# Order of the Gelu, the row turns, the maxima split and the last elementwise part in a one-core attention and expert kernel

## What was changed

- The Gelu of a block, and the small Exp after it, stand behind the two exponentials of its slot and no longer ahead of them.
- The turned rows of a block go through bank 3, one to several slots earlier, and no longer through one of the three banks of the exponentials.
- The maxima are split in a high and a low part by VectorE in SBUF before they are turned; TensorE turns both at once, and ScalarE, no longer VectorE, copies them out of PSUM.
- The four steps of `hidden` go two in each of two slots.
- The reload of expert rows, its sum and its tanh take a batch every second slot and no longer every slot.
- `final` goes in slots 243 to 246, 250 to 252 and 254; before, it went in 243 to 249 and 254.
- Filler matmuls of TensorE change: 384 columns in the lead-in, two of 512 columns behind the last `hidden`, and in the last slots into bank 0.

```diff
-def hidden_at(k):
-    return block_at(k, 1)
+def hidden_at(k, f):
+    return block_at(k, 1 + f // 2)
...
+def rows_slot(n):
+
+    if n == 0:
+        return START[0]
+    return next(k for k in range(START[n] - 1, START[n - 1] + 1, -1) if k % 8 in (0, 6))
+
+
+def rows_at(k):
+    return next((n for n in range(BLOCKS) if k == rows_slot(n)), None)
...
 def final_at(k):
 
-    if k == max(FINAL + BATCH + 1, 8 * (UNITS - 1) + 6):
-        return BATCH - 1
-    return k - FINAL if 0 <= k - FINAL < BATCH - 1 else None
+    late = 8 * (UNITS - 1) + 2
+    slots = [FINAL + b for b in range(4)] + [late + b for b in range(3)] + [late + 4]
+    return slots.index(k) if k in slots else None
...
             def maxima_rows(u):
 
-                sp.wait_ge(small_free, SMALL["turned maxima", u] + 1)
-                for row, part in ((24, m_hi), (25, m_lo)):
-                    sp.dma_start(q_stack[row:P:32, u % 4, :].bitcast(F32), part[:].bitcast(F32)).then_inc(m_rows, 16)
+                sp.wait_ge(small_copied, COPIED["turned maxima", u])
+                for part in range(2):
+                    sp.dma_start(q_stack[24 + part:P:32, u % 4, :].bitcast(F32), m_turned[16 * part:16 * part + 16, :].bitcast(F32))\
+                      .then_inc(m_rows, 16)
...
-                if 0 <= k - RELOAD < BATCH:
-                    b = k - RELOAD
+                b, part = divmod(k - RELOAD, 2)
+                if 0 <= b < BATCH and part == 0:
                     sp.wait_ge(scalar_free, SCALAR["exp", 2 * k - 1] + 1)
...
@@ ScalarE
             def slot(k):
 
-                n = gelu_at(k)
-                if n is not None:
-                    act.wait_ge(vector_free, VECTOR["hidden", n, FT - 1] + 1)
-                    h = h_f32[:, n % 2].rearrange("p f s -> p (f s)")
-                    A.activation(h, h, ACT.Gelu).then_inc(gelu_ready, 1)
-                    A.activation(warm[:, 0:1], eps[:], ACT.Exp)
                 if has_pair(k):
...
+                u = unit_at(k, -4)
+                if u is not None:
+                    act.wait_ge(small_full, SMALL["turned maxima", u] + 1)
+                    if u >= 1:
+                        act.wait_ge(m_rows, 32 * u)
+                    A.copy(m_turned[:], ps[0:32, 3, 0:P]).then_inc(small_copied, 1)
+                n = gelu_at(k)
+                if n is not None:
+                    act.wait_ge(vector_free, VECTOR["hidden", n, FT - 1] + 1)
+                    h = h_f32[:, n % 2].rearrange("p f s -> p (f s)")
+                    A.activation(h, h, ACT.Gelu).then_inc(gelu_ready, 1)
+                    A.activation(warm[:, 0:1], eps[:], ACT.Exp)
...
-                n = block_at(k, 0)
+                n = rows_at(k)
                 if n is not None:
-                    act.wait_ge(scalar_full, SCALAR["rows", n] + 1)
+                    act.wait_ge(small_full, SMALL["rows", n] + 1)
                     if n >= 1:
                         act.wait_ge(vector_full, VECTOR["hidden", n - 1, FT - 1] + 1)
-                    A.copy(x_cols[:], ps[:, scalar_bank("rows", n), :]).then_inc(scalar_free, 1)
+                    A.copy(x_cols[:], ps[:, 3, :]).then_inc(small_copied, 1)
...
@@ VectorE
+            def split_maxima(u, part):
+
+                whole, hi, lo = neg_max[:, u % 2, :], m_split[:, u % 2, 0], m_split[:, u % 2, 1]
+                if part == 0:
+                    dve.wait_ge(vector_free, VECTOR["maxima", 16 * u + 15] + 1)
+                    if u >= 2:
+                        dve.wait_ge(small_full, SMALL["turned maxima", u - 2] + 1)
+                    V.tensor_copy(hi, whole).then_inc(m_hi_ready, 1)
+                else:
+                    dve.wait_ge(m_hi_ready, u + 1)
+                    V.tensor_tensor(lo, whole, hi.bitcast(F32), ALU.subtract).then_inc(m_lo_ready, 1)
...
-                u = unit_at(k, -4)
-                if u is not None:
-                    dve.wait_ge(small_full, SMALL["turned maxima", u] + 1)
-                    if u >= 1:
-                        dve.wait_ge(m_rows, 32 * u)
-                    V.tensor_copy(m_hi[:], ps[0:16, 3, 0:P]).then_inc(m_hi_ready, 1)
-                    dve.wait_ge(m_hi_ready, u + 1)
-                    V.tensor_tensor(m_lo[:], ps[0:16, 3, 0:P], m_hi[:].bitcast(F32), ALU.subtract).then_inc(small_free, 1)
+                        if split is not None:
+                            split_maxima(split, j - j0)
...
@@ TensorE
-            def keep_busy(k):
-
-                pe.wait_ge(small_free, sum(1 for item in SMALL if small_slot(*item) < k))
-                T.matmul(ps[:, 3, 0:HS], ident, consts[:, 0:HS], start=True, stop=True)
+            def keep_busy(k, columns):
+
+                if has_pair(k + LEAD):
+                    pe.wait_ge(*small_done([item for item in SMALL if small_slot(*item) < k][-1]))
+                    bank = 3
+                else:
+                    pe.wait_ge(vector_free, len(VECTOR))
+                    bank = 0
+                T.matmul(ps[:, bank, 0:columns], ident, consts[:, 0:columns], start=True, stop=True)
 
             def slot(k):
                 scores(k)
-                if -LEAD < k < 0:
+                if k < 0:
+                    idle_work(7, 3 * P)
+                elif k < 2:
                     idle_work(7, SEQ)
+                if k == START[BLOCKS] + 1:
+                    keep_busy(k, SEQ)
+                    keep_busy(k, SEQ)
                 if k > START[BLOCKS] + 5 and k % 2 == 1:
-                    keep_busy(k)
+                    keep_busy(k, HS)
...
-                n = hidden_at(k)
-                if n is not None:
-                    hidden(n, 0)
                 uc = sums_at(k)
-                if uc is not None:
-                    sums(*uc)
-                if n is not None:
-                    for f in range(1, FT):
+                for f in range(FT):
+                    n = hidden_at(k, f)
+                    if n is not None:
                         hidden(n, f)
+                    if f == 0 and uc is not None:
+                        sums(*uc)
```

More of the change, by code:

```diff
@@ L154, in rows_part_at @@
 def rows_part_at(k):
-    return next((n for n in range(BLOCKS) if k == load_slot(START[n] - 3)), None)
+    return next((n for n in range(BLOCKS) if k == rows_slot(n) - 4 - (rows_slot(n) - 6) % 4), None)
 def second_part_at(k):
@@ L184, in readers @@
             small["output", u] = len(small)
-        n = block_at(k, 0)
+        n = rows_at(k)
         if n is not None:
-            scalar["rows", n] = len(scalar)
-        n = hidden_at(k)
-        if n is not None:
-            for f in range(FT):
+            small["rows", n] = len(small)
+        for f in range(FT):
+            n = hidden_at(k, f)
+            if n is not None:
                 vector["hidden", n, f] = len(vector)
@@ L198 @@
 VECTOR, SMALL, SCALAR = readers()
+COPIED = {item: n + 1 for n, item in enumerate(i for i in SMALL if i[0] in ("turned maxima", "rows"))}
+FREED = {item: n + 1 for n, item in enumerate(i for i in SMALL if i[0] in ("output", "result"))}
+EARLIER = dict(zip(list(SMALL)[1:], SMALL))
 def small_slot(kind, *of):
@@ L206, in small_slot @@
         return 8 * of[0] + 10
+    if kind == "rows":
+        return rows_slot(*of)
     return next(k for k in range(-LEAD, LAST) if result_at(k) == of)
@@ L278, in build @@
         neg_max = sb("neg_max", [P, 2, 16])
-        m_hi = sb("m_hi", [16, P], F32R)
-        m_lo = sb("m_lo", [16, P], F32R)
+        m_split = sb("m_split", [P, 2, 2, 16], F32R)
+        m_turned = sb("m_turned", [32, P], F32R)
         probs = sb("probs", [P, 8, SEQ])
@@ L356, in build, with small_done @@
         vector_full, vector_free = sem("vector_full"), sem("vector_free")
-        small_full, small_free = sem("small_full"), sem("small_free")
+        small_full, small_free, small_copied = sem("small_full"), sem("small_free"), sem("small_copied")
         scalar_full, scalar_free = sem("scalar_full"), sem("scalar_free")
-        m_hi_ready, m_rows = sem("m_hi_ready"), sem("m_rows")
+        m_hi_ready, m_lo_ready, m_rows = sem("m_hi_ready"), sem("m_lo_ready"), sem("m_rows")
+        def small_done(item):
+            return (small_copied, COPIED[item]) if item in COPIED else (small_free, FREED[item])
         v_ready = sem("v_ready")
@@ L469, in second_part @@
                 if n >= 2:
-                    sp.wait_ge(small_free, SMALL["result", n - 2, 3] + 1)
+                    sp.wait_ge(small_free, FREED["result", n - 2, 3])
                 for h in range(2):
@@ L593, in result_rows @@
             def result_rows(n):
-                pool.wait_ge(small_free, SMALL["result", n, 3] + 1)
+                pool.wait_ge(small_free, FREED["result", n, 3])
                 pool.tensor_copy(y_ids[:, n % 2, :], x_rows[:, n % 4, :, TOKEN]).then_inc(y_ids_ready, 1)
@@ L610, in slot @@
                 if u is not None and u < UNITS - 1:
-                    pool.wait_ge(small_free, SMALL["output", u] + 1)
```

(45 more changed lines are left out.)

## The program it belongs to

```python
xn = layernorm(x)
# attention with memory: 16 query heads of 8, 8 key heads, 512 keys
scores = einsum('bsnd,btnd->bnst', q4, k4) * scale
a_dot  = einsum('bnst,btnd->bsnd', softmax(scores), v4)
a_mem  = (elu(q) @ memory) / (elu(q) @ memory_norm)
s = a_dot * (1 - w) + a_mem * w
# mixture of 8 experts, the best 2 of each token
h1 = gelu(einsum('bth,efh->btef', xn, w1) + b1)
expert_outputs = einsum('btef,ehf->bteh', h1, w2) + b2
mixed = sum over the 2 best experts of weight * expert_outputs
out = x + s * silu(mixed)
```

## Where the time went without the edit

| | us |
|---|---|
| median of 3 runs (lowest, highest) | 617.87 (615.04, 618.63) |
| profiled execution, its own time | 616.73 |
| its span in the trace | 614.9 |
| TensorE (PE) busy | 537.8, 87% |
| VectorE (DVE) busy | 499.3, 81% |
| ScalarE (ACT) busy | 430.7, 70% |
| table loads of ScalarE at L702 and L703, 20 each | 25.7 and 25.7, 1283 ns each |
| mean granted TensorE clock | 0.974 of full |

### One profiled run, no edit

The page is one execution under the profiler, slowest core; times in us unless marked ns, Lnnn a source line. Parts: engine busy times, 40 slices in busy tenths (PEclk is TensorE's granted clock), DMA queues, the critical chain, the costliest instruction groups (busy, mean ns, idle before and its releaser), DMA issues.

```text
span 614.9 us, 11229 instructions
## 1 busy us (share of the span) xinstructions
PE 537.8 (87%) x3548; PEld 278.9 (45%) x3548; DVE 499.3 (81%) x1080; ACT 430.7 (70%) x723; POOL 210.7 (34%) x271
## 2 busy tenths in 40 slices
PE   1798897777999899999999989999999997879976
PEld 1744422233545455554555545555455553423322
DVE  5688989988888788888888888888888887667991
ACT  4446317767788678887778868788777887657863
POOL 6427777720033303333033330333313333234000
PEclk9899999999999899999999999999999999888997
DMA  9908852233453321544344432253345421073040
GB/s 249 303 17 241 240 166 76 85 98 116 102 140 109 98 70 55 150 116 123 100 140 128 115 89 74 74 155 106 111 112 127 140 77 41 25 194 110 2 114 25
DMA packets 69801, 70.87 MB, mean 115 GB/s; under 512 B 15984, under 2 KB 49008, under 8 KB 69744
## 3 DMA queue, kind: packets, MB, share of 16 engines
q1 hardware_dynamic: 65136, 60.65, 36.0%
q0 software_dynamic: 4608, 9.51, 4.8%
HBM read 45.85 MB, written 23.74 MB: 113 GB/s over the span
## 4 chain that ended last, share of the span: by engine, by line
PE 57%; ACT 15%; DVE 14%; issue 8%; DMA 2%; SPq 2%; POOL 0%; DVEq 0%
PE ps L1138 15%; PE ps L1076 15%; PE ps L1126 11%; DVE neg_max L899 6%; PE ps L1115 4%; ACT probs L710 4%; ACT L703 3%; ACT L702 3%; PE ps L1096 3%; ACT h_f L702 3%; PE ps L1021 2%; PE ps L1104 2%; ACT x_cols L723 1%; PE ps L987 1%; DMA x_rows<-x_slots 1%
## 5 line engine op out<-in xcount | busy, mean ns | idle before, releaser
L710 ACT ACTIVATE probs<-ps 128x512 f32<-128x512 f32 x512 | 278.3, 597 | 140.9 <-PE ps L1082 140.6
L899 DVE TENSOR_REDUCE neg_max<-ps 128x1 f32<-128x512 f32 x512 | 329.3, 685 | 47.6 <-PE ps L1076 35.5
L1076 PE MATMUL ps<-k_rot,q_stack 32*128 32x512 f32 x512 | 129.6, 499 | 37.2 <-DVE neg_max L899 21.2
L1138 PE MATMUL ps<-probs,v_pair 128*32 128x512 f32 x1024 | 140.5, 621 | 0.5 <-ACT probs L710 0.5
L1082 PE MATMUL ps<-q_stack,k_rot 32*128 32x512 f32 x512 | 130.5, 505 | 0.4
L1076 PEld LDWEIGHTS ps<-k_rot,q_stack 32*128 32x128 f32 x512 | 49.6, 183 | 160.9 <-DVE neg_max L899 106.8
L1126 PE MATMUL ps<-scratch,h_f 128*128 128x128 f32 x640 | 92.3, 287 | 0.5
L604 POOL DMA_INDIRECT y_tokens<-y_rows,y_ids x80 | 78.2, 977 | 33.2 <-issue 32.5
L1126 PEld LDWEIGHTS ps<-scratch,h_f 128*128 128x128 f32 x640 | 77.9, 192 | 20.5 <-issue 12.4
L923 DVE TENSOR_TENSOR h_f<-ps,bias 128x512 f32<-128x512 f32 x80 | 55.1, 688 | 30.9 <-PE ps L1115 30.9
L1115 PE MATMUL ps<-x_cols,scratch 128*128 128x256 f32 x320 | 79.4, 391 | 0.0
(11 more groups left out here) (108 smaller groups left out, 418.8 us busy)
## 6 DMA issues: line engine op xcount, KB each, us to landing
scratch<-in_w_experts SPq DMA_DIRECT2D x80, 256.0 KB, 3.0
x_slots<-pads SPq DMA_DIRECT2D x20, 260.0 KB, 6.4
x_rows<-x_slots SPq DMA_DIRECT2D x20, 260.0 KB, 3.2
q_stack<-q_rows SPq DMA_DIRECT2D x128, 36.0 KB
b_rows<-in_b_experts SPq DMA_DIRECT2D x40, 64.0 KB, 3.5
xs<-in_x SPq DMA_DIRECT2D x8, 256.0 KB, 5.0
q_rows<-q_split SPq DMA_DIRECT2D x8, 256.0 KB, 4.4
k_rows<-k_split SPq DMA_DIRECT2D x8, 256.0 KB, 4.4
```

The lines of the kernel that those rows point to most:

```text
L710: A.activation(probs[:, t % 8, :], ps[:, scalar_bank("exp", t), :], ACT.Exp, scale=SCALE)\
L899: V.tensor_reduce(neg_max[:, u % 2, 4 * j + c:4 * j + c + 1], ps[:, vector_bank("maxima", t), :], AX.X, ALU.max, negate=True).then_inc(vec ...
L1076: T.matmul(ps[:, vector_bank("maxima", 2 * i + j - j0), :], q_stack[r, u % 4, P * c:P * (c + 1)], k_rot[r, u // 2 % 3, :], start=True, sto ...
L1138: ins = T.matmul(ps[32 * j:32 * j + 32, 7, :], v_pair[:, u // 2 % 2, c, VW * j:VW * j + 32], probs[:, 4 * (c % 2) + j, :], start=(c == 0), ...
```

## Expected

TensorE was taken as close to the bound from 160 to 515 us, busy 94.5 of 100 us. Gains of 10 + 2 + 2 + 5 less 1 made 18 us, so about 600 us, range 589 to 610.

## On the chip

Slower: a run takes 1.0% more time than it did.

| | before | after |
|---|---|---|
| median of 14 runs each (us) | 618.09 | 624.08 |
| ratio after / before, 95% interval | | 1.0103 (1.0077 to 1.0129) |
| profiled execution: its own time, its span (us) | 616.73, 614.9 | 622.51, 620.7 |
| mean granted TensorE clock | 0.974 | 0.987 |

The account below looks back on a forecast made before the run.

Parts of the forecast that it names:

- What TensorE idles comes mostly from the chain through the Gelu; 0.5 us in each of 20 blocks will go: 10 us.: In the blocks: copying rows elsewhere and exponentials ahead of the Gelu save 0.5 of roughly 1 us idling each, 10 us.
- ScalarE's copies and a fuller small bank cost 1 us.: Cost set against the gains: ScalarE's 32 new copies and a fuller small bank, 1 us.
- It ends slower if the small bank's users make TensorE wait for a ScalarE copy behind two exponentials.: Slower case: 0.8 us in each of some 50 turns, 40 us against 18, about 640 us; chance of slower 0.06.
- About 2 us behind the last block, 2 at the reload, 5 near the end.: Behind the last block: last Gelu's hole 2 us; half reload rate and earlier split 2; four final parts ahead, 5.
- The reason given for the end: Near the end: seven final parts keep VectorE from an output TensorE waits for; with four ahead about 5 us go.

## Looking back

### Why the prediction was wrong

The prediction was 600 us, 18 us faster. The kernel became 6 us slower (624.08 beside 618.09, ratio 1.0103). **The main cause is the turned rows in bank 3.** With the rows alone put back into their old slot and bank, the kernel took 609.97 us, 14 us less than the change. Most of it is one wait: in 13 of 20 blocks ScalarE copies the value sums ahead of the rows, the rows hold bank 3 meanwhile, and TensorE's next `result` waits for the bank, 7.6 us in 10 waits. With just these two copies swapped the kernel took 615.03 us. (Below, 16 blocks are those of slots 47 to 191, timed in one profiled execution of each kernel.)

This is TensorE in the kernel before around a Gelu that ran from 290.19 to 292.10 us (start us, length us, engine, line, operation, output and inputs, and in brackets the idle time ahead and what ended it). L1115 are the hidden steps, L1138 the value sums, L1076 the next scores:

```profile
288.99 1.13 PE L1115 MATMUL ps<-x_cols,scratch 128*128 128x256 f32 x4
290.05 1.07 PE L1138 MATMUL ps<-probs,v_pair 128*32 128x512 f32 x8
291.04 2.86 PE L1115 MATMUL ps<-x_cols,scratch 128*128 128x256 f32 x12
294.25 0.50 PE L1076 MATMUL ps<-k_rot,q_stack 32*128 32x512 f32 x2 [0.35 <-ACT probs L710]
```

Point by point:

- *What TensorE idles comes mostly from the chain through the Gelu; 0.5 us in each of 20 blocks will go: 10 us.* This step failed. The Gelu did lie on the chain of waits, but while it ran TensorE had four hidden steps and the value sums to do. Around the Gelu shown above it was without work for 0.35 us. The gaps between TensorE's records in 16 blocks show 1.06 us of idling a block before, and only 0.22 of it, in 11 waits, ended with exponentials; the rest ended with the maxima (0.27), with readers of bank 3 (0.23) and, in three waits, with a load of rows (0.29). By this reading 0.22 us a block, 4 us in all, was the most that this move could give. With the rows and the hidden steps put back, but the Gelu still behind the exponentials, the 16 blocks took 309.8 us, and 308.9 before: no gain of the 8 us that 0.5 in each would make. The block was also mis-sized: 17.6 us is one of 8 slots, and the mean of 16 blocks is 19.3.
- *ScalarE's copies and a fuller small bank cost 1 us.* This was the second failed step, and the larger one: the rows cost 11.6 us in 16 blocks (322.0 us with them in bank 3, 310.5 with them back). The number of copies was counted, but not what stands ahead of each in ScalarE's order, nor who needs the bank next.
- *It ends slower if the small bank's users make TensorE wait for a ScalarE copy behind two exponentials.* The sentence against the forecast named nearly the mechanism that came. It put 0.8 us on 50 turns; the records of the change show 10 such waits of 0.76 us on average (7.6 us). But the copy stood behind that of the value sums and not behind the exponentials: ahead of one of these waits ScalarE was idle for 0.65 us, until the value sums were done. As only the rows are turned into bank 3 and copied behind another copy, the count could have been read off the schedule.
- *About 2 us behind the last block, 2 at the reload, 5 near the end.* These 9 us held in sum, in part by luck. Behind the last block 16.9 us became 15.4 (slots 209 to 215); that goes with the Gelu's place, since with the rows put back and the Gelu ahead again this stretch took 16.9. At the reload 16.2 became 13.8 (215 to 224); its rate and the earlier split were not tried apart. From slot 240 on 36.4 became 29.2. Between, slots 224 to 240 gave back 1.5, but this stretch took between 27.3 and 33.0 us in the edits of the change, with mean clocks of 1.00 and 0.74. The reason given for the end failed: with the final parts put back in a row the end took 30.3 us, so the spread gives about 1 us, and not the 5. The other 6 fit a filler matmul that had waited 3.9 us in bank 3 and now writes bank 0, which was not tried alone.

Three things stay open. With the rows copied first, the 16 blocks still take 3.3 us more than with the rows back. The slot to which the rows move is 0.65 to 0.78 us longer, and the slot that they leave only 0.38 to 0.49 shorter, in 14 of 16 blocks; whether the bank or the earlier slot does that was not tried. With the rows back, the 16 blocks take 1.5 us more than before, of which 0.7 go when the hidden steps go back into one slot too; the rest no run assigns. And ahead of slot 47 all kernels with the change take 1.6 to 5.7 us more than before, which no run assigns either.

### What to carry to other kernels

A step that lies on the chain of waits is not yet time to win: look at what the bounding engine does meanwhile, and take as the ceiling the idle time of that engine that ends with this step (0.22 us a block here, not the 1.06 of all its idling). Before a result goes through a shared PSUM bank, list who uses the bank next and what its reader does first; an engine that copies in program order passes its wait for something unrelated on to the bank's next writer, and here swapping two copies was worth 9 us. Filler work that shares a bank with real work inherits that bank's waits.

### What the runs showed of the hardware

A short gap of TensorE can cost twice. With the rows put back, the hidden steps split and the Gelu ahead of the exponentials, TensorE waited about 2 us in a block; the stretch of 4 us behind it had a granted clock of 0.57, between the two levels of 1.2 and 2.4 GHz but near the lower, and the next eight hidden matmuls took 3.45 us, where the same eight take 1.99 in the change at a clock of 1.00. The Trainium skill, page "TensorE: Matmul & The Clock Gate", section "What's actually happening", names these two levels and says that the clock gate sets them by how busy the engine has been. The trace agrees in this: the busy stretch ahead ran at 1.00, and the fall came after the wait.

Not every such gap is followed by a fall. In this kernel TensorE waited 20 times for exponentials for 1.5 to 2.1 us. Within 2 us of the end of the wait, the granted clock fell to half 12 times; 8 times it stayed at full. The length of the wait alone does not decide it: behind one of 2.05 us, which ended at 228.2, the clock was 1.00 from 228.5 to 231.5, and behind one of 1.79 us, which ended at 287.7, it was 0.50 from 288.7 to 291.7.
